# Two sixteen-head attentions: order of the tensor engine's step, a second buffer for turned exponentials, one or two score and turning buffers

**Profile.** One profiled execution on the slowest core, in us unless ns is written; L12 is line 12 of the kernel. 1 busy time (PEld: TensorE's weight loads), 2 busy tenths in 40 slices (PEclk: granted clock), 3 DMA queues, 4 the chain that ended last, 5 costly groups with the idle time before them and its releaser, 6 DMA issues. The chain is left out here.

```text
span 6750.8 us, 113228 instructions
## 1 busy us (share of the span) xinstructions
PE 5149.7 (76%) x33132; PEld 3573.2 (53%) x33132; DVE 4387.9 (65%) x10941; ACT 3232.2 (48%) x5879; POOL 2033.9 (30%) x1374
## 2 busy tenths in 40 slices
PE   6776677667769969967777988984849657497777
PEld 5664444446657737724545755753534435343564
DVE  6995666669977737735665756755936359363774
ACT  6775766757765535535664544543030330303223
POOL 6995111149964414402213413410030000300110
PEclk8998999989989989989998999995569755698889
DMA  1000777710000000000000000000020000200000
GB/s 28 0 0 16 246 232 233 238 51 0 0 10 1 0 14 0 0 9 1 1 1 11 0 3 11 0 3 14 0 51 0 1 14 0 51 0 13 0 0 16
DMA packets 162591, 213.91 MB, mean 32 GB/s; under 512 B 54804, under 2 KB 90984, under 8 KB 162408
## 3 DMA queue, kind: packets, MB, share of 16 engines
q1 hardware_dynamic: 160360, 207.73, 9.8%
q0 software_dynamic: 2048, 4.20, 0.3%
HBM read 104.91 MB, written 106.95 MB: 31 GB/s over the span
## 5 line engine op out<-in xcount | busy, mean ns | idle before, releaser
L1795 POOL TENSOR_TENSOR l0b_S<-l0b_sim 128x1024 f32<-128x1024 f32 x256 | 494.1, 1970 | 153.4 <-ACT l0b_sim L1858 133.6
L1795 POOL TENSOR_TENSOR l0a_S<-l0a_sim 128x1024 f32<-128x1024 f32 x256 | 494.4, 1970 | 84.9 <-ACT l0a_sim L1858 62.8
L1928 DVE SCALAR_TENSOR_TENSOR l0b_w<-l0b_S,l0b_best,l0b_SG 128x1024 f32<-128x1024 f32 x256 | 311.1, 1276 | 8.7 <-ACT l0b_SG L1875 4.1
L1830 PE MATMUL l0a_WT<-ident,l0a_w 128*128 128x128 f32 x2048 | 266.2, 285 | 65.8 <-DVE l0a_w L1928 60.6
L1928 DVE SCALAR_TENSOR_TENSOR l0a_w<-l0a_S,l0a_best,l0a_SG 128x1024 f32<-128x1024 f32 x256 | 311.1, 1276 | 7.7 <-ACT l0a_SG L1875 4.1
L1830 PE MATMUL l0b_WT<-ident,l0b_w 128*128 128x128 f32 x2048 | 263.9, 282 | 65.3 <-DVE l0b_w L1928 60.0
L1830 PEld LDWEIGHTS l0a_WT<-ident,l0a_w 128*128 128x128 f32 x2048 | 235.9, 146 | 111.0 <-DVE l0a_w L1928 111.0
L830 DVE CUSTOM_DVE_ANT_0 l0att_S<-l0att_SC,l0att_BD 128x256 f32<-128x256 f32 x512 | 195.5, 419 | 151.4 <-PE l0att_SC L636 130.0
L781 ACT ACTIVATE l1att_E<-l1att_S,l1att_least 128x128 f32<-128x128 f32 (+1 forms) x512 | 215.1, 454 | 160.4 <-DVE l1att_least L830 160.4
L1830 PEld LDWEIGHTS l0b_WT<-ident,l0b_w 128*128 128x128 f32 x2048 | 232.4, 145 | 111.5 <-DVE l0b_w L1928 111.5
L1875 ACT ACTIVATE l0a_SG<-l0a_S 128x1024 f32<-128x1024 f32 x256 | 260.1, 1024 | 55.1 <-DVE l0a_w L1928 50.2
(11 more groups left out here) (707 smaller groups left out, 14456.8 us busy)
## 6 DMA issues: line engine op xcount, KB each, us to landing
shifted_rows<-l0att_XS SPq DMA_DIRECT2D x256, 384.0 KB, 2.6
l0att_BD<-shifted_rows SPq DMA_DIRECT2D x256, 256.0 KB, 2.9
enter_raw<-L_attn_w SPq DMA_DIRECT2D x4, 512.0 KB, 7.0
token_rows<-l2ar_rows SPq DMA_DIRECT2D x32, 64.0 KB, 1.5
l2ae_wgt<-L_ffn_gate_w SPq DMA_DIRECT2D x32, 64.0 KB
l2ae_wut<-L_ffn_up_w SPq DMA_DIRECT2D x32, 64.0 KB
l2ae_wdt<-L_ffn_down_w SPq DMA_DIRECT2D x32, 64.0 KB
token_rows<-l2br_rows SPq DMA_DIRECT2D x32, 64.0 KB, 1.5
```

The costliest lines, as they stand in the source:

```text
L1795: pool.tensor_tensor(S[:, h, :].rearrange("p (a c) -> p a c", a=NK), a, c, ALU.add).then_inc(sm["summed"], 1)
L1830: o = pe.matmul(WT[:, n // 4, (n % 4) * P:(n % 4 + 1) * P], w[:, h % W_RING, n * P:(n + 1) * P], ident[:, :], start=h == 0 and n % 4 == 0, ...
L1928: dve.scalar_tensor_tensor(w[:, h % W_RING, :], S[:, h, :], best[:, s, h, 7:8], SG[:, h % SG_RING, :], ALU.is_ge, ALU.mult).then_inc(sm["w ...
```

**Old kernel.**

| | us |
|---|---|
| median of 3 runs | 6770.65 (6769.74 to 6771.25) |
| profiled execution, its own time | 6752.55 |
| its span in the trace | 6750.8 |
| rel attention in the span | about 640 to 1396 |
| rope attention in the span | about 3022 to 3550 |

**Computes.**

```
x = x + L0_attn(layernorm(x))   # relative positions: softmax(((q+u) k^T + rel_shift((q+v) r^T)) / sqrt(8)) v
...
x = x + L1_attn(layernorm(x))   # causal, rotary positions: softmax(mask(rot(q) rot(k)^T / sqrt(8))) v, then W_o
```

**Modification.** The diff below is cut to what it does to the two attentions.

- `ET` gets a second buffer, by couples; ET0 and ET1 wait for `values` of one couple earlier than before.
- `SC` has one buffer in both kinds; with rope `TU` has two, one for each head.
- Strips are made five pairs ahead instead of four.
- SC(j+1) moves behind TU1, ahead of the v part (rel) or of qk (rope).
- With rope PE's step begins with TU0 and TU1, and DVE does S0 and S1 together at the start of its step.

```diff
-    NS = 1 if rel else 2
+    NT = 1 if rel else 2
-        ET = ph.sb("ET", [P, 4, len(blocks), P])
+        ET = ph.sb("ET", [P, 2, 4, len(blocks), P])
-        SC = ph.ps("SC", [P, NS, 2, 2, L])
-        TU = ph.ps("TU", [P, 4, P])
+        SC = ph.ps("SC", [P, 2, 2, L])
+        TU = ph.ps("TU", [P, NT, 4, P])
...
-                    until(pe, sm["shifted"], 4 * (p + 1 - NS))
+                    until(pe, sm["shifted"], 4 * p)
...
-                    until(pe, sm["et_copied"], 2 * p + h)
+                    until(pe, sm["et_copied"], 2 * p + h + 1 - NT)
...
-                def step(b, j):
+                def rel_step(b, j):
                     distance_rows(b, j + 3, 0)
-                    scores(b, j + NS - 1)
-                    spread_out(b, j + 4, "qk")
+                    spread_out(b, j + 5, "qk")
                     turn(b, j - 1, 0)
                     distance_rows(b, j + 3, 1)
                     if j % 2 == 1:
                         values(b, j - 2)
                     turn(b, j - 1, 1)
-                    spread_out(b, j + 4, "v")
+                    scores(b, j + 1)
+                    spread_out(b, j + 5, "v")
                     extras(b, j)
 
-                steps(pe, step)
+                def rope_step(b, j):
+                    turn(b, j - 1, 0)
+                    turn(b, j - 1, 1)
+                    if j % 2 == 1:
+                        values(b, j - 2)
+                    scores(b, j + 1)
+                    spread_out(b, j + 5, "qk")
+                    extras(b, j)
+
+                steps(pe, rel_step if rel else rope_step)
...
-                    keep_strips(b, j + 4)
+                    keep_strips(b, j + 5)
...
-                        until(dve, sm["valued"], 8 * b + j // 2)
+                        until(dve, sm["valued"], 8 * b + j // 2 - 1)
...
                     shift(b, j, 0)
+                    if not rel:
+                        shift(b, j, 1)
...
-                    shift(b, j, 1)
+                    if rel:
+                        shift(b, j, 1)
                     keep_turned(b, j - 1, 1)
-                    keep_strips(b, j + 4)
+                    keep_strips(b, j + 5)
```

More of the change, by code:

```diff
@@ L635, in scores @@
                             rows = slice(64 * h, 64 * h + 64)
-                            o = pe.matmul(SC[:, j % NS, h, t, 0:keys(t)], strips[rows, g, 0, t * P:(t + 1) * P],
+                            o = pe.matmul(SC[:, h, t, 0:keys(t)], strips[rows, g, 0, t * P:(t + 1) * P],
                                           strips[rows, g, 1, 0:keys(t)], start=True, stop=True)
@@ L644, in turn @@
                     until(pe, sm["exped"], 4 * p + 2 * h + 2)
-                    until(pe, sm["et_copied"], 2 * p + h)
+                    until(pe, sm["et_copied"], 2 * p + h + 1 - NT)
                     for i, (t, c) in enumerate(blocks):
-                        o = pe.transpose(TU[:, i, :], E[:, j % 2, h, t, c * P:(c + 1) * P], ident[:, :])
+                        o = pe.transpose(TU[:, h % NT, i, :], E[:, j % 2, h, t, c * P:(c + 1) * P], ident[:, :])
                     o.then_inc(sm["turned"], 1)
@@ L683, in values @@
                             o = pe.matmul(OT[32 * h:32 * h + 32, g // 2 % 2, first:L], V[:, j // G % 2, c, 2 * g - 2 + h, :],
-                                          ET[:, h, i:i + 2 - first // P, :], start=c == 0, stop=c == 1)
+                                          ET[:, j // 2 % 2, h, i:i + 2 - first // P, :], start=c == 0, stop=c == 1)
                     o.then_inc(sm["valued"], 1)
@@ L829, in shift @@
                         dve.sem_inc(sm["passed"], 1)
-                        dve.tensor_tensor_reduce(S[:, j % 2, h, t, 0:keys(t)], SC[:, j % NS, h, t, 0:keys(t)], add, -scale, 3e38,
+                        dve.tensor_tensor_reduce(S[:, j % 2, h, t, 0:keys(t)], SC[:, h, t, 0:keys(t)], add, -scale, 3e38,
                                                  ALU.add, ALU.min, least[:, j % 2, h, t:t + 1]).then_inc(sm["shifted"], 1)
@@ L836, in keep_turned @@
                         until(dve, sm["turned"], 2 * p + h + 1)
-                        until(dve, sm["valued"], 8 * b + j // 2)
-                        dve.tensor_copy(ET[:, 2 * (j % 2) + h, :, :], TU[:, 0:len(blocks), :]).then_inc(sm["et_copied"], 1)
+                        until(dve, sm["valued"], 8 * b + j // 2 - 1)
+                        dve.tensor_copy(ET[:, j // 2 % 2, 2 * (j % 2) + h, :, :], TU[:, h % NT, 0:len(blocks), :]).then_inc(sm["et_copied"], 1)
                 def keep_strips(b, j):
```

**Predicted.** No engine is full; waits in chains set the steps, with rel around DVE. Rel -62, its loop trips +11, rope +17, its trip gap -12 make -46 us: 6725 us, range 6668 to 6778.

**Effect.** Run time went down by 1.2%.

The changed kernel takes 6689.35 us, median of 4 runs (6683.83 to 6692.52), against 6770.95 us before; ratio 0.9876, 95% interval 0.9859 to 0.9893. It is 82 us faster. The two profiled executions differ by 69 us (6752.55 and 6683.83); the one of before was among the quickest of its kernel. The time lies in the range given. It is outside the likeliest case (6697 to 6755, the sum at 6725) and inside the one called "faster still" (6660 to 6697).

What follows compares the result with a forecast made beforehand.

Steps and rivals of the forecast that it cites:

- likeliest case: Both attentions: the prediction's own sum of -46 us, 6725 us, taken as 6697 to 6755; chance 0.55.
- faster still: Rel steps: PE's group changes pass while PE waits, some 0.3 us less each, -38 us, 6687; chance 0.20.
- the chain that was priced: Rel: v copy, qk, TU0, ET0, second shift, SC, v matmuls, v copy; 4.38 us even, 4.62 odd.
- the sum of the even step: Rel: the new chain's links in an even step, 4.38 us, against 4.26 before.
- The sequence's own work: Rel, eight steps: 3.9 us before, less 1.2 for keep_outs in DVE's wait, plus 0.7 for PE's extras.
- The other rel term: Rel loop trips: less of DVE's 3.47 us gap is covered, 1.6 us more in each of 7, +11 us.
- the covered trip gap: Rope loop trips: the 2.50 us gap, about 1.7 in the open, is covered by DVE's slack, -12 us.
- The loop of the single SC bank: Rope: SC, four shifts, hand-over, next SC, 2.45 us; under 3.08, so one buffer costs nothing.
- the chain over ACT: Rope: SC, qk, strips copy, head 1's exponential, TU1, next SC; 3.08 us even, 3.98 odd; +17 us.
- One score buffer decides with rope: Rope: DVE's late shifts hold SC, at worst 1.6 us added to every step, +205 us, 6930; chance 0.07.
- The values stall only moves: Rel: TU1 behind values holds ET1 and v copy, odd steps keep 5.57 us, +61 us, 6786; chance 0.08.
- Longer hand-overs: Rel: new chain's hand-overs take 0.2 us more each step, +26 us, extras +19 more, 6751 to 6770; chance 0.10.

Runs made afterwards that it cites:

- The run with half the read: Changed kernel with half of each read of the skewed distances left out, same number of transfers: 6666.34 us.
- with the exponentials first: Changed kernel; with rope ACT takes head 1's exponentials ahead of the strips' copy instead of behind it: 6609.61 us.
- The two runs on the buffer: Second ET buffer taken away from the changed kernel: 6746.47 us; second ET buffer alone added to the kernel before: 6671.64 us.
- both reorderings: Changed kernel with rope's head 1 exponentials ahead of the strips' copy and rel's v matmuls ahead of the next scores: 6615.34 us.

**Why the prediction came out as it did.**

**Direction and mechanism were right with rel.** Both waits went, the chain that was priced took their place, odd steps became limited by values and TU1 on PE, and the trips cost more. The size was too small: the steady steps gave 16 x (36.82 - 43.26) = -103 us where -62 was forecast. The largest mis-sized term is the sum of the even step, 4.38 against 4.08 measured: 1.2 us of the 2.6 that eight steps were put too high (39.4 against 36.82). Four links were taken too long: v copy to qk 0.06 (987.24 to 987.30) for 0.13, shift to scores 0.05 for 0.13, scores to the v matmuls 0.33 for 0.38, v matmuls to their copy 0.54 for 0.64; together the missing 0.30. Odd steps make another 0.3 us. The sequence's own work cost 36.82 - 4 x 4.08 - 4 x 4.54 = 2.3 us of eight steps, where 3.4 was taken; that is the remaining 1.1. These three errors all went the same way.

**The other rel term was too optimistic.** Of the -103 us, 76.2 are left in the span, so 27 went elsewhere; +11 was forecast, for trips alone. The trips were about right: by the starts of the scores, the step of a trip and the one behind it take 4.2 us more than undisturbed ones after the change (mean of six), 2.2 before, so 2.0 x 7 = 14 us. The distances were costed at nothing, with the transfers' share raised only to 0.82; shifts that wait for them stand at 15.2 us above. The gap at a trip grew in this execution as well, for one from 3.47 to

```profile
1032.64 0.42 DVE L839 CUSTOM_DVE_ANT_0 l0att_S<-l0att_SC,l0att_BD 128x256 f32<-128x256 f32 x1 [4.50 <-issue]
```

The forecast reckoned with the gap alone. The granted clock has a part that it left out: right behind the trip it is at 0.50, the lower of its two levels, in five of six trips after the change (1034.2 to 1037.6 in the one above), in two of six before. What that costs was not tried by itself. The run with half the read puts the transfers' part at 15 us of the span with rel, little above the scatter named there. So the sum with rel is off by only 25 us because 41 us too little gain and 16 us too little cost partly cancel.

**With rope the net was right, by two errors of opposite sign, and so by luck.** The chain was the right one; it was 0.1 us (even) and 0.2 us (odd) shorter than priced (2.95 and 3.74 for 3.08 and 3.98), so the steady steps give 16 x (29.26 - 29.33) = -1 us for +17. The -12 for the covered trip gap did not stay: after the change the trips' gaps are hidden in most cases, but 8 of the 16 sequences have one step of 5.8 to 6.2 us where the others have 4.5. The granted clock tells why, in two such steps and an undisturbed one:

```profile
3025.30:3028.00 2.70, 2.70 (x25) 1.91 (x23) 1.36 (x4) 0.57 (x2) 0.27 (x1) 0.58 0.00 0
...
3084.10:3088.60 4.50, 3.16 (x38) 2.11 (x38) 2.63 (x12) 2.64 (x7) 2.89 (x4) 1.00 0.00 0
...
3206.00:3209.50 3.50, 3.50 (x28) 2.33 (x28) 1.48 (x4) 0.85 (x3) 0.53 (x1) 0.50 0.00 0
```

In the slow steps PE falls to about half of its clock, the lower of its two levels, after it has waited 1.3 us for the `keep_out` copy behind an earlier pause of 1.0 us. The undisturbed step has the same two waits (1.34 us ahead of 3086.57, 1.05 ahead of 3083.65), so they alone do not decide it. Some 8 x 1.4 = 11 us is about what the covered gaps gave. That the fall is the whole cause was not tried by itself; with the exponentials first, the mean granted clock of the rope stretch is 1.00.

The loop of the single SC bank was priced too high, at 2.45 us. It takes 1.91: from the scores at 3091.54 to the last read of the shifts at 3093.40, and 0.05 for the hand-over as with rel; the shortest rope steps with the exponentials first are as long. That changed nothing here, as the chain over ACT is longer.

**What the prediction did not see.** With rope it named only TU1's wait for ET0 as removed, not the 67.4 us in which ET waited for values; it never asked what the ET buffer alone would do there. It priced the whole new order and found it level. The two runs on the buffer show what stands behind that level result: 35 us to be won, hidden by the new chain. What the second TU bank and the single SC bank do apart from the order was not tried.

**The rivals.** "One score buffer decides with rope" did not happen: scores waited for shifts 4.1 us in 420. The Trainium skill ("Perfetto Trace Analysis", section "Optimizing Tensor Performance") advises to rotate independent matmul groups through PSUM banks. For SC in the changed kernel the trace shows next to no price for not doing so, these 4.1 us; once the exponentials go first it grows to 17.1 us in 360. "The values stall only moves" did not happen either: odd steps are 4.5 us, not 5.57. "Longer hand-overs" had the wrong sign. "Faster still" had the right size by another route, shorter hand-overs rather than hidden group changes: the 0.21 us between scores and v matmuls still stands.

**What to carry to other kernels.**

When a wait is moved, write down the new closed chain link by link, and look in it for an instruction that stands there only by its engine's order; with rope that was the strips' copy ahead of the second exponential, and exchanging the two was worth another 73 us of the scores' span (474.6 to 401.2). Try each part of a change alone: the second buffer by itself, in the old order, was as fast as the whole change, because a part that wins alone can be hidden by another chain that a second part closes. And when steps get shorter, ask what runs at a fixed rate beside them: with rel the transfers were at a share of 0.85 and swallowed the next shortening whole.

**What the runs showed of the hardware that was not expected.**

- Hand-overs between engines were down to 0.05 us (last read of a shift at 989.98 to the scores' weight load at 990.03), less than half of what the rows of before gave where several waits stood together (0.13).
- DVE's pause at a loop trip in the rel attention, with nothing visible to wait for, was 3.5 us on the mean before (transfers' share 0.72), 4.1 us after (0.85), 4.0 without the buffer (0.76), 3.7 with both reorderings (0.87) and 3.6 with half of each read (0.65). It does not follow the share.
- The granted clock fell to 0.50 in 8 of 16 rope sequences of the changed kernel, after waits that the other sequences have as well.
- Landing of the distances' reads went from 2.9 us (median, share 0.72) to 3.5 us (share 0.85); with half of each read it was 2.4 us.
